# Heads attention in four parts of 256 tokens instead of two of 512

**Profile.** How to read it: one execution, slowest core, us unless ns; L and a number is a source line. 1 busy time by engine, 2 the same in 40 slices (tenths; PEclk the granted TensorE clock), 3 DMA queues, 4 the chain that set the end, 5 groups by cost and what they waited for, 6 DMA issues and landing times.

```text
span 3642.0 us, 58138 instructions
## 1 busy us (share of the span) xinstructions
PE 3334.7 (92%) x18620; PEld 2868.1 (79%) x18620; DVE 2156.5 (59%) x3492; ACT 1628.7 (45%) x2976; POOL 703.4 (19%) x840
## 2 busy tenths in 40 slices
PE   7999997798794999989499999999999999999986
PEld 6788676687573878855488878888889999999976
DVE  3466523466433444312677767777777777777786
ACT  3233323333221123421366655655556666666665
POOL 0144100244100111011033321111111111222211
PEclk9999998899597999679699999999999999999998
DMA  3443333333133322043377767777778888888887
GB/s 102 151 125 121 103 101 107 104 117 98 35 114 101 110 76 82 21 143 141 118 230 224 224 208 225 240 241 242 242 242 252 257 260 261 269 267 267 286 284 253
DMA packets 227075, 641.22 MB, mean 176 GB/s; under 512 B 26192, under 2 KB 77808, under 8 KB 226960
## 3 DMA queue, kind: packets, MB, share of 16 engines
q1 hardware_dynamic: 190592, 524.75, 42.5%
q0 software_dynamic: 34256, 110.81, 12.5%
q10 hardware_dynamic: 2112, 4.19, 0.3%
HBM read 568.30 MB, written 71.45 MB: 176 GB/s over the span
## 4 chain that ended last, share of the span: by engine, by line
PE 43%; DMA 4%; issue 2%; DVE 1%; ACT 1%; POOL 0%; SPq 0%; POOLq 0%; DVEq 0%; ACTq 0%
PE bank L1833 16%; PE bank L1835 9%; PE bank L1848 5%; PE bank L1850 5%; PE bank L1849 5%; DMA raw<-in_e_w 3%; PE bank L1820 2%; DMA out<-e_y,e_sidx 1%; PE bank L1853 1%; PE bank L1852 1%; DVE e_gu_lo L1712 0%; ACT e_gu_hi L1770 0%; DVE e_dn_lo L1712 0%; POOL tmp_slots L1697 0%; ACT e_dn_hi L1770 0%
## 5 line engine op out<-in xcount | busy, mean ns | idle before, releaser
L1833 PE MATMUL bank<-e_xT,e_gu_hi 128*128 128x512 f32 (+8 forms) x3696 | 766.1, 349 | 17.8 <-DVE e_xT L1719 7.6
L1833 PEld LDWEIGHTS bank<-e_xT,e_gu_hi 128*128 128x128 f32 x3696 | 612.2, 189 | 66.1 <-issue 13.1
L1712 DVE TENSOR_TENSOR e_gu_lo<-raw,e_gu_hi 128x1024 fp32r<-128x1024 f32 x468 | 563.4, 1224 | 117.7 <-ACT e_gu_hi L1770 113.3
L1770 ACT ACTIVATE e_gu_hi<-raw 128x1024 fp32r<-128x1024 f32 x468 | 485.0, 1053 | 119.1 <-DMA raw<-in_e_w 82.2
L1835 PEld LDWEIGHTS bank<-e_xT,e_gu_lo 128*128 128x128 f32 x3696 | 479.7, 190 | 14.3
L1835 PE MATMUL bank<-e_xT,e_gu_lo 128*128 128x256 f32 (+8 forms) x3696 | 485.0, 274 | 0.0
L1712 DVE TENSOR_TENSOR e_dn_lo<-raw,e_dn_hi 128x1024 fp32r<-128x1024 f32 x252 | 308.7, 1225 | 90.4 <-ACT e_dn_hi L1770 84.5
L1848 PE MATMUL bank<-e_dn_hi,e_hT 128*128 128x512 f32 x780 | 317.7, 407 | 7.1 <-POOL e_wcol L1677 7.1
L1850 PE MATMUL bank<-e_dn_hi,e_hT 128*128 128x512 f32 x780 | 309.4, 397 | 0.0
L1849 PE MATMUL bank<-e_dn_lo,e_hT 128*128 128x512 f32 x780 | 309.2, 396 | 0.0
L1770 ACT ACTIVATE e_dn_hi<-raw 128x1024 fp32r<-128x1024 f32 x252 | 265.2, 1052 | 26.6 <-DMA raw<-in_e_w 26.4
(11 more groups left out here) (304 smaller groups left out, 5883.3 us busy)
## 6 DMA issues: line engine op xcount, KB each, us to landing
raw<-in_e_w SPq DMA_DIRECT2D x720, 512.0 KB, 4.7
a_cT<-in_ctxT SPq DMA_DIRECT2D x32, 1024.0 KB, 6.7
h_raw<-in_heads_w SPq DMA_DIRECT2D x48, 512.0 KB, 3.7
q_hw<-in_head_w SPq DMA_DIRECT2D x32, 512.0 KB, 3.2
m_raw<-in_wo SPq DMA_DIRECT2D x64, 256.0 KB, 2.7
tmp_kvr<-c_row SPq DMA_DIRECT2D x32, 384.0 KB, 7.4
q_x<-in_x SPq DMA_DIRECT2D x8, 512.0 KB, 3.3
m_wv<-in_head_v SPq DMA_DIRECT2D x32, 128.0 KB, 2.0
```

The costliest lines, as they stand in the source:

```text
L1712: v.tensor_tensor(w_at(j)[1][:], raw_at(j)[:], w_at(j)[0][:], ALU.subtract).then_inc(s.w_lo, 1)
L1770: act.activation(w_at(j)[0][:], raw_at(j)[:], ACT.Copy).then_inc(s.w_hi, 1)
L1833: pe.matmul(out[:, :, 0:n], w[0][:, k, :], xT[:, k, :, 0:n], start=(k == 0), stop=False)
```

**Old kernel.**

- time, median of 3 runs: 3646.2 us (3642.75 to 3648.77)
- the profiled execution: its own time / its span: 3643.61 us / 3642.0 us
- mean granted TensorE clock: 0.945
- PE (TensorE matmul) busy: 3334.7 us, 92%
- DVE (VectorE) busy: 2156.5 us, 59%
- ACT (ScalarE) busy: 1628.7 us, 45%
- POOL (GpSimd) busy: 703.4 us, 19%
- weight pieces of the heads stage: 48 of 512 KB, 3.7 us from issue to landing
- cast of a piece (POOL) / its low part (DVE): 1042 ns / 1226 ns
- eviction of 64x512 by ACT / by DVE: 683 ns / 756 ns

**Task.**

```python
def _L0_attn_ref(x, Wq, bq, Wk, bk, Wv, bv, Wo, bo):   # x: [16, 64, 1024], layernormed
    H, D = (16, 64)
    q = (x @ Wq.T + bq).reshape(B, S, H, D)
    k = (x @ Wk.T + bk).reshape(B, S, H, D)
    v = (x @ Wv.T + bv).reshape(B, S, H, D)
    ...
    qk = jnp.einsum('bshd,bstd->bsht', q, k) / jnp.sqrt(jnp.float32(D))
    att = jax.nn.softmax(qk, axis=-1)
    out = jnp.einsum('bsht,bstd->bshd', att, v)
    out = jnp.swapaxes(out, 1, 2).reshape(B, S, E)
    return out @ Wo.T + bo
```

**Modification.** The tokens are cut into four parts of 256 (two tiles, four batches). Part p lies on partition half p % 2, so `hT` holds two parts. Each part goes through all 24 pieces of weights, so the pieces are loaded, cast and split four times, and each matmul is 256 tokens wide. Three turns of two tiles stand between the parts. A step holds one batch's attention and six pieces; there are twelve steps, and four batches stay alone. x has four buffers with a semaphore each, and two tiles of it are loaded first, then three pieces of weights.

```diff
+PARTS = 4
+QB = B // PARTS
+QT = T // PARTS
+XTILES = QT // P
...
-        x = sb("x", [P, D])
+        x = [sb(f"x{i}", [P, D]) for i in range(HTILES)]
...
-        xT = pair("xT", [P, KC, HT])
+        xT = pair("xT", [P, KC, QT])
...
-        hT = [sb(f"T{n}", [P, HALF_B * GRP, NH, LQ // GRP]) for n in "qkv"]
+        hT = [sb(f"T{n}", [P, QB * GRP, NH, LQ // GRP]) for n in "qkv"]
...
         PIECE = 3 * KC
+        PER = PIECE // QB
...
-        def rows_of(half):
-
-            return slice(half * DH, (half + 1) * DH)
+        def rows_of(part):
+
+            return slice(part % 2 * DH, (part % 2 + 1) * DH)
...
-            turns()
-            for i in range(HALF_B):
-                steps(i, PIECE + 3 * i)
+            for part in range(1, PARTS):
+                turns(part)
+                for i in range(QB):
+                    steps((part - 1) * QB + i, part * PIECE + PER * i)
             alone()
...
-                load_x(0)
-                load_w(0)
+                for t in range(XTILES):
+                    load_x(t)
+                for j in range(HRING):
+                    load_w(j)
                 sp.dma_start(bias[:], d.heads_b[:, :]).then_inc(s.c_in, 16)
                 sp.dma_start(bmask[:], d.bmask[:, :]).then_inc(s.c_in, 16)
-                for t in range(1, HTILES):
+                for t in range(XTILES, HTILES):
                     load_x(t)
-                    load_w(t) if t < HRING else None
                 for j in range(HRING, PIECE):
                     load_w(j)
...
                 def first():
                     norm(0)
                     split_weights(0)
-                    for t in range(HTILES):
-                        if t + 1 < HTILES:
-                            norm(t + 1)
+                    for t in range(XTILES):
+                        norm(t + 1)
                         split_x(t)
                     split_weights(1)
...
                 def step(i, j):
-                    ahead(j)
-                    take_odd(j)
-                    invert(i)
-                    if i + 1 < HALF_B:
-                        mask(i + 1)
-                    ahead(j + 1)
-                    take_odd(j + 1)
-                    ahead(j + 2)
-                    take_odd(j + 2)
+                    for k in range(PER):
+                        ahead(j + k)
+                        take_odd(j + k)
+                        if k == 1:
+                            invert(i)
+                        if k == 2 and (i + 1) % QB:
+                            mask(i + 1)
+                    t = (i // QB + 2) * XTILES + i % QB
+                    if i % QB < XTILES and HTILES <= t < TT:
+                        norm(t)
                     take_out(i)
...
-                            mm = pe.matmul(ps[PROJ[j % 2]][:], parts[a][:, k, :], xT[z][:, k, :],
+                            mm = pe.matmul(ps[PROJ[j % 2]][:, 0:QT], parts[a][:, k, :], xT[z][:, k, :],
                                            start=(a == 0 and z == 0 and k == 0), stop=(z == 1 and k == KC - 1))
...
                 def step(i, j):
                     project(j)
+                    project(j + 1)
                     turn_v(i)
-                    if i + 1 < HALF_B:
+                    if (i + 1) % QB:
                         scores(i + 1)
-                    project(j + 1)
+                    project(j + 2)
+                    project(j + 3)
                     turn_p(i)
-                    project(j + 2)
+                    project(j + 4)
+                    project(j + 5)
                     weighted(i)
```

More of the change, by code:

```diff
@@ L833, in heads @@
         sb = lambda n, s, t=F32: ctx.enter_context(nc.sbuf_tensor(f"h_{n}", s, t))
-        s = semaphores(nc, ctx, "h", "raw_in0 raw_in1 raw_in2 c_in x_in x_free xn_ready xn_free ln sq spare x_turned xT_hi xT_lo"
+        s = semaphores(nc, ctx, "h", "raw_in0 raw_in1 raw_in2 c_in x_in0 x_in1 x_in2 x_in3 x_free xn_ready xn_free ln sq spare x_turned xT_hi xT_lo"
                        " w_hi w_lo proj_done taken_act taken_dve score_done masked mx shift exps inverse turned pT_taken v_turned"
@@ L838, in heads @@
         raw_in = (s.raw_in0, s.raw_in1, s.raw_in2)
+        x_in = (s.x_in0, s.x_in1, s.x_in2, s.x_in3)
         raw = [sb(f"raw{i}", [P, KC * P]) for i in range(HRING)]
@@ L881, in load_x @@
                 def load_x(t):
-                    if t > 0:
-                        sp.wait_ge(s.x_free, t)
+                    if t >= HTILES:
+                        sp.wait_ge(s.x_free, t - HTILES + 1)
                     for b in range(2):
-                        sp.dma_start(x[b * LQ:(b + 1) * LQ, :], rows[2 * t + b]).then_inc(s.x_in, 16)
+                        sp.dma_start(x[t % HTILES][b * LQ:(b + 1) * LQ, :], rows[2 * t + b]).then_inc(x_in[t % HTILES], 16)
                 def load_w(j):
@@ L894, in store @@
                     sp.dma_start(d.o2[i], og[:].rearrange("p g n -> p (g n)")).then_inc(s.o_st, 16)
-                load_x(0)
-                load_w(0)
+                for t in range(XTILES):
+                    load_x(t)
+                for j in range(HRING):
+                    load_w(j)
                 sp.dma_start(bias[:], d.heads_b[:, :]).then_inc(s.c_in, 16)
                 sp.dma_start(bmask[:], d.bmask[:, :]).then_inc(s.c_in, 16)
-                for t in range(1, HTILES):
+                for t in range(XTILES, HTILES):
                     load_x(t)
-                    load_w(t) if t < HRING else None
                 for j in range(HRING, PIECE):
                     load_w(j)
[L905 to L912, removed]
+                for part in range(1, PARTS):
+                    for i in range(QB):
+                        at = part * PIECE + PER * i
+                        for j in range(PER):
+                            load_w(at + j)
+                        if i < XTILES and (part + 1) * XTILES + i < TT and (part + 1) * XTILES + i >= HTILES:
+                            load_x((part + 1) * XTILES + i)
+                        if (part - 1) * QB + i > 0:
+                            store((part - 1) * QB + i - 1)
+                for i in range((PARTS - 1) * QB - 1, B):
                     store(i)
@@ L917, in _ @@
             def _(g):
-                for j in range(2 * PIECE):
+                for j in range(PARTS * PIECE):
                     g.wait_ge(raw_in[j % HRING], (j // HRING + 1) * 16)
@@ L928, in norm @@
                 def norm(t):
-                    norm_tile(v, x, stats, mv, sd, rstd, xn[t % HTILES], s, t, 2)
+                    v.wait_ge(x_in[t % HTILES], (t // HTILES + 1) * 32)
+                    layernorm_steps(v, x[t % HTILES], stats, mv, sd, rstd, xn[t % HTILES], s, t)
                 def split_x(t):
@@ L933, in split_x @@
                         v.wait_ge(s.xT_hi, 2 * t + m + 1)
-                        at_t = slice(t % HTILES * P, (t % HTILES + 1) * P)
+                        at_t = slice(t % XTILES * P, (t % XTILES + 1) * P)
                         v.tensor_tensor(xT[1][:, 4 * m:4 * m + 4, at_t], ps[XT[t % 2][m]][:].rearrange("p (k m) -> p k m", m=P),
@@ L942, in take_odd @@
                 def take_odd(j):
-                    half, n, c = j // PIECE, j % PIECE // KC, j % KC
+                    part, n, c = j // PIECE, j % PIECE // KC, j % KC
                     if j == 0:
@@ L946, in take_odd @@
                     v.wait_ge(s.proj_done, j + 1)
-                    v.tensor_scalar(hT[n][rows_of(half), :, 2 * c + 1, :], ps[PROJ[j % 2]][DH:P, :].rearrange("p (g t) -> p g t", g=HALF_B * GRP),
+                    v.tensor_scalar(hT[n][rows_of(part), :, 2 * c + 1, :], ps[PROJ[j % 2]][DH:P, 0:QT].rearrange("p (g t) -> p g t", g=QB * GRP),
                                     bias[DH:P, j % PIECE:j % PIECE + 1], None, ALU.add).then_inc(s.taken_dve, 1)
@@ L974, in ahead @@
                 def ahead(j):
-                    if j + 2 < 2 * PIECE:
+                    if j + 2 < PARTS * PIECE:
                         split_weights(j + 2)
@@ L988, in piece, with turns @@
                     ahead(j)
-                    if j % 4 == 2 and j // 4 < HTILES:
-                        norm(HTILES + j // 4)
+                    if j == 4:
+                        norm(HTILES - 1)
                     take_odd(j)
-                def turns():
-                    for t in range(HTILES, 2 * HTILES):
+                def turns(part):
+                    for t in range(part * XTILES, (part + 1) * XTILES):
                         split_x(t)
-                    mask(0)
+                    mask((part - 1) * QB)
                 def step(i, j):
-                    ahead(j)
-                    take_odd(j)
-                    invert(i)
-                    if i + 1 < HALF_B:
-                        mask(i + 1)
-                    ahead(j + 1)
-                    take_odd(j + 1)
-                    ahead(j + 2)
-                    take_odd(j + 2)
+                    for k in range(PER):
```

(74 more changed lines are left out.)

**Effect.** The kernel now needs 0.74% less time.

| | before | after |
|---|---|---|
| time, median | 3646.4 us (3642.75 to 3648.77, 4 runs) | 3619.8 us (3616.26 to 3625.8, 4 runs) |
| span of the profiled execution | 3642.0 us | 3614.6 us |
| mean granted TensorE clock | 0.945 | 0.952 |

The ratio is 0.9926, with a 95% interval of 0.9914 to 0.9938: 26.6 us faster. The forecast was 3649 us, with a range of 3630 to 3671, so the time lies outside it on the fast side.

What follows compares the result with a forecast made beforehand. The prediction took TensorE, kept full by the projections at granted clock 0.98 to 0.99, as the bound. Its terms +42 - 26 - 23 + 8 = +1, plus 2 us for looser evictions and steps, gave 3649 us, range 3630 to 3671.

Steps and rivals of the forecast that it cites:

- the price of a 256-wide matmul: Projections: 2304 matmuls 256 wide at 0.139 us each take 320 us, against 278 us for the 512-wide ones: +42 us.
- Attention moved beside projections: Attention: four more batches move beside projections, at 4.4 us each there against 10.9 us alone: -26 us.
- The ramp: Before the first projection: two tiles suffice and their loads don't wait, so it starts near 1139 instead of 1162.1: -23 us.
- The turns: Between parts: three of two tiles at about 5.5 us replace one of four tiles at 8.6 us: +8 us.
- The 2 us that were added for looser steps: Steps beside projections: evictions and steps no longer fit as tightly, 2 us added to the sum.
- The fast side: Projections: 256-wide matmuls at 0.127 us each would put the kernel near 3620 us; chance of any faster result 0.31.

**Why the prediction was wrong.**

**The main cause of the outcome.** The kernel became 26.6 us faster (3646.4 to 3619.8 us) through two gains. Four batches of attention moved from a stretch of their own, where TensorE's granted clock is 0.5, to beside the projections. That stretch shrank by 45.0 us and the projections with the attention beside them grew by 28.5, of which 7.7 is the price of narrower matmuls and 20.8 the moved attention, so the move is worth 24 us. The ramp, from the first load of x to the first projection, lost 20.7 us. Three turns (transposes of the next tokens and the first scores) instead of one took back 10.5 us: -45.0 + 20.8 - 20.7 + 10.5 + 7.7 = -26.7. With the attention of four batches put back alone in the kernel after the change, it took 3641.4 us, 21.6 more; with only the loads of x put ahead in the kernel before, it took 3628.3 us, 17.6 less than before.

**The step that failed: the price of a 256-wide matmul.** The prediction charged the 2304 projection matmuls of 256 columns at 0.139 us each, 320 us against 278 for the 512-wide ones, and so +42 us. The chip charges 0.120 us against 0.2333 for a 512-wide one, 276.5 us against 268.8, +7.7 us. With each 512-wide projection matmul of the kernel before split in two and nothing else changed, the kernel took 3654.4 us, 8.5 more than before. The error was in reading the trace. The 0.139 us is 13.34 us of busy time over 96 matmuls of a line that runs in blocks of eight between blocks of another line. Each block is counted from its first start to its last end, and the last matmul's tail of 0.16 us lies under the next block: 8 x 0.120 + 0.16 = 1.12 us, 0.140 each. The trace of before shows this in its own timeline, in the experts, where the two lines alternate:

```profile
1800.37 1.12 PE L1835 MATMUL bank<-e_xT,e_gu_lo 128*128 128x256 f32 x8
1801.33 2.02 PE L1833 MATMUL bank<-e_xT,e_gu_hi 128*128 128x512 f32 x8
1803.18 1.10 PE L1835 MATMUL bank<-e_xT,e_gu_lo 128*128 128x256 f32 x8
```

Start to start, the eight narrow ones take 1801.33 - 1800.37 = 0.96 us and the eight wide ones 1803.18 - 1801.33 = 1.85 us. The figure used for the wide matmuls came from long runs of one line, 24 or more, where a tail counts once or not at all, so the comparison put the tail mostly on one side. The 34 us between +42 and +7.7 are more than the 29 between the forecast and the result.

The Trainium skill, page "TensorE: Matmul & The Clock Gate", section "Back-to-back issue gap", gives N/2.4 + 2.5 ns for isolated matmuls at the full clock. The projections here are no such case, as each has a weight load beside it in a stream. By that formula 256 columns take 109 ns and 512 take 216, which as an estimate would make the split cost 3 us. The runs show 120 and 233 ns, so the part beside the columns (N/2.4) is 13 and 20 ns here, and the measurement decides.

**Attention moved beside projections: right, with two misses that nearly cancel.** The prediction said -26 us, from 10.9 us for a lone batch and 4.4 beside projections. The profiles give 45.0 - 20.8 = 24 us, 11.25 for a lone batch and 5.2 beside projections. The 4.4 was too low by the same misreading: it took 142 us of busy time for 576 wide matmuls, which at 0.2333 need 134.4. Taken directly, the stretches with attention hold 177.1 - 134.4 = 42.7 us beside the projections for eight batches before, and 270.2 - 207.4 = 62.8 us for twelve after, 5.3 and 5.2 a batch.

What makes the lone batch dear is the clock. It runs at 0.50, the 1.2 GHz level, with TensorE idle for only 0.73 of 10.84 us. These rows of the kernel after show the same work, first beside projections and then alone. L1168 transposes the probabilities, L1150 is the scores, L1177 the weighted sum.

```profile
1304.19 1.04 PE L1168 MATMUL bank<-ident,h_pr 128*128 128x128 f32 x8
1324.85 2.00 PE L1150 MATMUL bank<-h_Tk,h_Tq 64*128 64x128 f32 x16
1405.21 1.90 PE L1177 MATMUL bank<-h_vg,h_pT 128*128 128x64 f32 x16
...
1512.40 3.65 PE L1177 MATMUL bank<-h_vg,h_pT 128*128 128x64 f32 x16 [0.73 <-issue]
1516.88 3.72 PE L1150 MATMUL bank<-h_Tk,h_Tq 64*128 64x128 f32 x16
1520.54 1.97 PE L1168 MATMUL bank<-ident,h_pr 128*128 128x128 f32 x8
```

Over these three rows the clock costs 9.34 - 4.94 = 4.4 us of the 5.6 that lie between 10.84 us for the lone batch and 5.2. The transposes of v add 1.11 - 0.71 = 0.4, and the wait of 0.73 makes up the rest. With 48 unread matmuls added, the batch ran at clock 1.00 (2.4 GHz) and took 11.03 us, of which 5.3 are its own. The filler also fills the waits, and no run shows a lone batch at the full clock without it.

The Trainium skill, same page, section "HAM oscillation — how this bites in real kernels", describes TensorE falling to half rate when its work comes in bursts between waits, and advises a loop that keeps it fed. The remedy agrees with these runs, where the filled batches ran at clock 1.00; the long waits of its example are not here.

**The ramp: right in mechanism and near in size.** Forecast -23 us, measured -20.7: the first projection came 27.6 us after the first load, 2.4 later than said. VectorE waited 4.98 us for the cast of the first piece of weights, which now loads behind two tiles, before it could normalise tile 1; and the last split waited for tile 2, as said. Most of this gain isn't owed to the smaller parts: in the kernel before, with its four tiles and only their loads put ahead, the ramp was 30.7 us.

**The turns: right, and undersized.** The prediction took one turn of 8.6 us before and three of 5.5 after: +8, measured +10.5. They took 6.4, 5.8 and 6.9 us. Each idles 1.9 us for the last split of x before the scores, and the scores of the first and the third ran partly at half clock, 2.62 and 3.19 us where 2.05 is usual. The first projections behind these two turns ran at half clock too, 1.71 to 1.87 us for eight matmuls where 0.96 is usual, those behind the second did not; this is not in the 10.5 but in the stretches that follow (91.0 and 90.6 us against 88.6). The 2 us that were added for looser steps had no counterpart: TensorE is busy all through the steps.

**The fast side was named, partly by luck.** The prediction gave about 3620 us for narrow matmuls at 0.127 us, and left that outside its range on the strength of the misread row. The result is 3619.8, but the price is 0.120: that case charged the narrow matmuls +15 us where they cost 7.7, and those 7 us are made up by three misses of about 2 us each the other way, in the moved attention, the ramp and the turns.

**What to carry to other kernels.**

Price a stream by start-to-start times in the timeline. Busy time divided by count carries the tail of every block, and blocks of eight 256-wide matmuls look 16% too dear. Halving the width of a matmul can be nearly free (7.7 on 269 us here), and it pays when it lets work that can't hold the full clock by itself run beside work that can. Before crediting a restructuring with a shorter ramp, try the loads alone: here they gave 17.6 of the 20.7 us.

**What the hardware showed that was not expected.**

- Extra work can be nearly free. 192 unread matmuls in four lone batches (23 us at 0.120 each) lengthened that stretch by 6.2 us, since the granted clock was 0.84 in the first filled batch and 1.00 in the others, instead of 0.50.
- A TensorE that is busy for 10.11 of 10.84 us, with transposes and narrow products, stayed at 0.50 through batch after batch. A high busy share in the profile is no sign of the full clock.
- The pace of a 256-wide projection matmul at half clock is 1.71/8 = 0.214 us, which is 256 cycles of 1.2 GHz (0.213). At full clock it is 0.120, and 256 cycles of 2.4 GHz are 0.107. So in these rows the part beside the columns shows only at the full clock.
- The fall at a turn is not regular. In the kernel after, the first projections ran at half clock behind the first and the third turn; in the run with filler in the lone batches, whose code is the same up to there, behind the second and the third. The wait of TensorE was 1.90 us in all six turns.
